# A two-layer gated attention stack: head pairs on partition halves, encoder sums by token

### What is the reference?

```python
# layer 0, cross attention over the context, 16 heads of 8 channels
qn, kn = l2norm(q), l2norm(k)                       # q of x, k and v of ctx
attn = einsum('bhqd,bhkd->bhqk', qn, kn) ** 2       # squared scores, no softmax
out = einsum('bhqk,bhkd->bqhd', attn, v).reshape(B, S, 128) @ Wo.T + bo
# layer 0, feed-forward with inputs and weights quantized to fp4 and back
# layer 1, masked cross attention with one head
# layer 1, encoder layer, 16 heads of 8, then 8 experts, the best two by gate
probs = softmax(einsum('bqhd,bkhd->bhqk', q, k) * 8 ** -0.5)
src = norm(src + einsum('bhqk,bkhd->bqhd', probs, v).reshape(B, S, 128) @ Wo + bo)
w = top2(softmax(src @ gW + gb))                    # token x expert
y = einsum('ne,end->nd', w, relu(src @ W1[e] + b1[e]) @ W2[e] + b2[e])
```

### What was edited?

- **First attention, by pairs.** Keys and values are made apart in `a_kv`: keys as before (four matmuls, now of 128 columns), values in 16 matmuls with 64 columns of weights (the context of one batch) and 64 moving columns (the even or the odd heads), so that the value of an even head lies on partitions 0 to 63 and that of an odd one on 64 to 127. A new helper `paired` replaces `scores` in `a_s0` and `a_sh`: partition half h holds the heads of parity h, in 16 matmuls of 128 moving columns per tile instead of 8 of 256; the loop over the 32-channel row groups is the outer one. `a_av` keeps its 16 matmuls per tile and gives its result in the plain channel order (`oT0` instead of `oX`), so `a_o0` is four matmuls of 128 columns with the plainly transposed `woT`; `wox` and its spreading go.
- **Encoder sums by token.** The stationary operand of `s_av` is now PT4 (64 columns) and `vz4` moves, 18 columns a head pair: 16 values and two columns of ones that give the row sums (set once in `s_w`); 16 matmuls per tile instead of 32, `ones4` goes. `s_o` takes 32 reciprocals per partition for two tiles and divides by token into `o4`. A new stage `s_ot` transposes `o4` (four transposes into B1, a copy by ScalarE to `oT4`) before `s_o4`.
- **Gates.** `s_gt` is one transpose of 32 columns instead of four; `e_bias` is one matmul of 512 columns with a block-diagonal `b2_s`, loaded in four pieces behind a new memset of GpSimd (`p_b2`).
- **Order.** All lists of `ORDER` are new. TensorE's has 384 dummy transposes instead of 462; `a_wo` stands first in it. SP's list begins `c_m:0 a_c:0 l_1:0 a_x:0 a_c:1 c_m:1 a_x:1 a_c:2 a_x:2 l_e:0 c_m:2`: `l_1` stands ahead of x and context of group 2, `l_e` behind the x of group 4.

```diff
-        vz0 = sb("vz0", [T * Q4, Q4, 48])
+        vz0 = sb("vz0", [TB * Q4, 2, 32])
...
-        oX = sb("oX", [T, 2, S])
+        oT0 = sb("oT0", [N])
...
-        vz4 = sb("vz4", [TB * Q4, 2, 32])
+        VW = 2 * HD + 2
+        vz4 = sb("vz4", [TB, PAIRS, VW]); o4 = sb("o4", [T, P])
...
-                    sp.dma_start(b2_s[0:E, :], b2).then_inc(ld_e, 16)
+                    sp.wait_ge(p_b2, 1)
+                    for t in range(T):
+                        sp.dma_start(b2_s[E * t:E * t + E, t, :], b2).then_inc(ld_e, 16)
...
+                pl.memset(b2_s[:], 0.0).then_inc(p_b2, 1)
...
-                    copy(wo2[:], A1[:].rearrange("p (w n) -> p w n", w=4)).then_inc(free["A1"], 1)
+                    copy(woT[:], A1[:, 0:P]).then_inc(free["A1"], 1)
...
+                def s_ot(g, k):
+                    filled(act, "s_ot", g)
+                    filled(act, "s_o4", g - 1)
+                    if g == 0:
+                        filled(act, "a_o0", OTHER[0])
+                    copy(oT4[:], B1[:]).then_inc(free["B1"], 1)
...
-                    copy(wT[0:E], B2[0:E, 512:1024]).then_inc(free["B2"], 1)
+                    copy(wT[0:T * E], B2[0:T * E, 512:512 + P]).then_inc(free["B2"], 1)
...
-                    ve.memset(wox[:], 0.0).then_inc(vset, 1)
                     ve.wait_ge(setup, 4)
-                    ve.tensor_reduce(headmask[:], ident[:].rearrange("p (r j d) -> p j r d", r=Q4, j=Q4), AX.XY, ALU.add)
-                    ve.wait_ge(ld_o, 16 * LOADS_O)
-                    ve.wait_ge(vset, 3)
-                    for b in range(2):
-                        for w in range(2):
-                            last = ve.tensor_copy(
-                                wox[:, 2 * b + w].rearrange("p (c h x d) -> p c h x d", c=Q4, h=2, x=2)[:, :, :, b, :],
-                                raw0[:, 3].rearrange("p (c w h d) -> p c w h d", c=Q4, w=2, h=2)[:, :, w])
-                    last.then_inc(vset, 1)
+                    ve.tensor_reduce(headmask[:], ident[:].rearrange("p (r j d) -> p j r d", r=Q4, j=Q4), AX.XY, ALU.add)\
+                        .then_inc(vset, 1)
...
-                    ve.memset(ones4[:], 0.0).then_inc(vset, 1)
-                    ve.wait_ge(vset, 6)
+                    ve.wait_ge(setup, 7)
                     for h in range(2):
-                        for pair in range(2):
-                            at = 16 * pair + 8 * h
-                            ve.memset(ones4[64 * h:64 * h + 64, pair, at:at + HD], 1.0).then_inc(vset, 1)
+                        ve.memset(vz4[64 * h:64 * h + 64, :, :, 2 * HD + h], 1.0).then_inc(vset, 1)
...
-                    ve.reciprocal(rc4[:], B1[:, N // 2:N]).then_inc(v_rc, 1)
+                    sums = B1[:, 0:2 * PAIRS * VW].rearrange("p (x n) -> p x n", n=VW)
+                    ve.reciprocal(rc4[:], sums[:, :, 2 * HD:VW]).then_inc(v_rc, 1)
                     ve.wait_ge(v_rc, 2 * g + p + 1)
-                    ve.tensor_tensor(oT4[:, N // 2 * p:N // 2 * p + N // 2], B1[:, 0:N // 2], rc4[:], ALU.mult)\
+                    if p == 0:
+                        filled(ve, "s_ot", g - 1)
+                    ve.tensor_tensor(o4[:, 2 * p:2 * p + 2, :].rearrange("p t (r h d) -> p (t r) h d", h=2, d=HD),
+                                     sums[:, :, 0:2 * HD].rearrange("p x (h d) -> p x h d", d=HD), rep(rc4[:], 3, HD), ALU.mult)\
...
-                    pe.wait_ge(vset, 4)
+                    pe.wait_ge(ld_o, 16 * LOADS_O)
                     claim(pe, "a_wo", g)
-                    turned(A1, wox).then_inc(full["A1"], 1)
+                    pe.transpose(A1[:, 0:P], raw0[:, 3, :], ident[:]).then_inc(full["A1"], 1)
...
-                        last = mm(of(g, "A2")[:, 2 * P * t:2 * P * t + 2 * P], cT[:, g % 2, P * t:P * t + P],
-                                  w0T[:, 1:3, :].rearrange("p w n -> p (w n)"))
+                        mm(of(g, "A2")[:, P * t:P * t + P], cT[:, g % 2, P * t:P * t + P], w0T[:, 1, :])
+                    for tb in range(TB):
+                        for h in range(2):
+                            last = mm(of(g, "A2")[64 * h:64 * h + 64, 512 + S * tb:512 + S * tb + S], cT[:, g % 2, S * tb:S * tb + S],
+                                      w0T[:, 2, :].rearrange("p (r h d) -> p r h d", h=2, d=HD)[:, :, h, :])
...
+                def paired(R, t, stationary, moving, rows_):
+                    for r in rows_:
+                        rng = slice(32 * r, 32 * r + 32)
+                        at = 512 * (r % 2) + 256 * (r // 2)
+                        for b in range(2):
+                            tb = 2 * t + b
+                            for h in range(2):
+                                last = mm(R[64 * h:64 * h + 64, at + 2 * S * b:at + 2 * S * b + 2 * S],
+                                          stationary[rng, S * tb:S * tb + S],
+                                          moving[rng, tb].rearrange("p (q h) s -> p q h s", h=2)[:, :, h, :])
...
-                    scores(of(g, "A2"), t, of(g, "kT0"), of(g, "hT0"), (0, 1)).then_inc(p_row0, 1)
+                    paired(of(g, "A2"), t, of(g, "kT0"), of(g, "hT0"), (0, 1)).then_inc(p_row0, 1)
...
-                    scores(of(g, "A2"), t, of(g, "kT0"), of(g, "hT0"), (2, 3)).then_inc(full[bank_of("a_s0", g)], 1)
+                    paired(of(g, "A2"), t, of(g, "kT0"), of(g, "hT0"), (2, 3)).then_inc(full[bank_of("a_s0", g)], 1)
...
-                    for w in range(2):
-                        for h2 in range(2):
+                    for b in range(2):
+                        for q in range(2):
                             for c in range(Q4):
-                                n = 2 * w + h2
-                                last = mm(of(g, "A1")[32 * c:32 * c + 32, P * t + S * w:P * t + S * w + S],
-                                          of(g, "vz0")[:, Q4 * t + c].rearrange("p x d -> p (x d)")[:, 48 * n - 16 * h2:48 * n - 16 * h2 + 32],
-                                          of(g, "A0")[:, t % 2, head_at(Q4 * c + n):head_at(Q4 * c + n) + S], h2 == 0, h2 == 1)
+                                at = 512 * (c % 2) + 256 * (c // 2) + 2 * S * b + S * q
+                                last = mm(of(g, "A1")[32 * c:32 * c + 32, P * t + S * b:P * t + S * b + S],
+                                          of(g, "vz0")[:, Q4 * (2 * t + b) + c, q, :], of(g, "A0")[:, t % 2, at:at + S], q == 0, q == 1)
...
-                                last = mm(of(g, "A2")[64 * b:64 * b + 64, P * t:P * t + P], of(g, "oX")[:, t, w, :], wo2[:, 2 * b + w, :],
-                                          w == 0, w == 1)
+                        last = mm(of(g, "A2")[:, P * t:P * t + P], of(g, "oT0")[:, P * t:P * t + P], woT[:])
...
-                    for side in range(2):
+                        pe.wait_ge(vset, 6)
+                    for pr in range(PAIRS):
                         for b in range(2):
-                            at = 256 * side + P * (t % 2) + S * b
-                            for q in range(2):
-                                for c in range(Q4):
-                                    pr = 2 * c + q
-                                    last = mm(B1[32 * c:32 * c + 32, at:at + S],
-                                              ones4[:, q, :] if side else vz4[:, Q4 * (2 * t + b) + c, q, :],
-                                              PT4[:, P * pr + S * b:P * pr + S * b + S], q == 0, q == 1)
+                            at = VW * (PAIRS * (t % 2) + pr)
+                            last = mm(B1[64 * b:64 * b + 64, at:at + VW], PT4[:, P * pr + S * b:P * pr + S * b + S],
+                                      vz4[:, 2 * t + b, pr, :])
                     if t % 2:
                         last.then_inc(full["B1"], 1)
 
+                def s_ot(g, k):
+                    freed(pe, "s_av", g, 2)
+                    claim(pe, "s_ot", g)
+                    turned(B1, o4).then_inc(full["B1"], 1)
...
-                        last = pe.transpose(B2[0:E, 512 + P * t:512 + P * t + P], wgt[:, g % 2, t, :], ident[:])
-                    last.then_inc(full["B2"], 1)
+                    pe.transpose(B2[0:T * E, 512:512 + P], wgt[:, g % 2].rearrange("p t e -> p (t e)"), ident[:])\
+                        .then_inc(full["B2"], 1)
...
-                        last = mm(Y[:, P * t:P * t + P], wT[0:E, P * t:P * t + P], b2_s[0:E, :])
-                    last.then_inc(full["Y"], 1)
+                    mm(Y[:], wT[0:T * E, :], flat(b2_s[0:T * E])).then_inc(full["Y"], 1)
...
-        w.20:0 a_ctx:0 w.5:0 a_w:0 w.16:0 a_ctx:1 a_kv:0 a_wo:0 w.27:0 a_n1t:0 w.23:0 a_q:0 w.29:0 f_wd:0 w.11:0
-        a_kv:1 w.10:0 a_kt:0 a_qt:0 w.22:0 a_s0.0:0 a_sh.0:0 w.8:0 a_s0.1:0 a_sh.1:0 a_av.0:0 a_n1t:1 a_s0.2:0
-        a_sh.2:0 a_av.1:0 a_s0.3:0 a_sh.3:0 a_av.2:0 a_av.3:0 a_q:1 a_o0:0 w.65:0 a_n1t:2 f_w:0 w.15:0 f_qxt:0 w.5:0
...
+        w.20:0 a_wo:0 a_w:0 w.7:0 a_ctx:0 w.5:0 a_kv:0 a_ctx:1 w.10:0 a_n1t:0 w.5:0 a_q:0 w.18:0 a_kv:1 w.24:0
```

(19 more changed lines are left out.)

345 lines of the change are left out of this document (162 added, 183 removed).

### What does the profiler show before the change?

The page is one execution under the profiler, slowest core; times in us unless marked ns, Lnnn a source line. Parts: engine busy times, 40 slices in busy tenths (PEclk is TensorE's granted clock), DMA queues, the critical chain, the costliest instruction groups (busy, mean ns, idle before and its releaser), DMA issues.

```text
span 742.0 us, 18995 instructions
## 1 busy us (share of the span) xinstructions
PE 693.6 (93%) x7998; PEld 497.9 (67%) x7998; DVE 536.1 (72%) x1150; ACT 412.1 (56%) x680; POOL 213.1 (29%) x544
## 2 busy tenths in 40 slices
PE   6988899998999999999999999999999999998983
PEld 5867586586567766766777667666776677666652
DVE  3806667898789777997888887888778765555522
ACT  1444546655755776648565666576646465634331
POOL 7012051065123313342335213060513134003302
PEclk8999999999999999999999999999999999999998
DMA  4430001000000000100000000000000000000000
GB/s 121 125 92 1 2 15 37 2 2 16 2 23 16 1 2 2 38 15 2 9 15 16 1 2 2 23 2 10 10 7 2 2 15 2 1 2 2 15 14 15
DMA packets 23971, 12.65 MB, mean 17 GB/s; under 512 B 6408, under 2 KB 23376, under 8 KB 23888
## 3 DMA queue, kind: packets, MB, share of 16 engines
q1 hardware_dynamic: 21840, 10.51, 5.2%
q10 hardware_dynamic: 2048, 0.94, 0.5%
HBM read 9.35 MB, written 2.10 MB: 15 GB/s over the span
## 4 chain that ended last, share of the span: by engine, by line
PE 75%; DVE 13%; ACT 4%; POOL 4%; issue 2%; DMA 1%; POOLq 0%; DVEq 0%
PE B L909 17%; PE A L909 17%; PE Y L909 16%; PE H L909 14%; PE B L1155 4%; PE B L913 2%; PE H L918 2%; PE A L913 2%; ACT pool L423 1%; DMA cin<-in_ctx_dram 1%; ACT xn L428 1%; POOL hs L344 1%; DVE stats L633 1%; PE A L1051 1%; DVE pool L886 1%
## 5 line engine op out<-in xcount | busy, mean ns | idle before, releaser
L909 PE MATMUL H<-xmT,w_s 128*128 128x512 f32 x256 | 137.1, 617 | 7.0 <-ACT pool L423 7.0
L423 ACT ACTIVATE pool<-H,b_s 128x512 f32<-128x512 f32 x128 | 87.6, 684 | 92.5 <-PE H L909 92.2
L334 POOL TENSOR_TENSOR hs<-stats 128x4 f32<-128x4 f32 x48 | 13.9, 289 | 429.8 <-DVE stats L633 429.7
L909 PEld LDWEIGHTS Y<-w_s,pool 128*128 128x128 f32 x1024 | 121.2, 192 | 21.0 <-issue 17.6
L909 PE MATMUL Y<-w_s,pool 128*128 128x128 f32 x1024 | 127.0, 277 | 2.3 <-DVE pool L886 1.4
L886 DVE SCALAR_TENSOR_TENSOR pool<-Y,wgt,pool 128x128 f32<-128x128 f32 x256 | 71.9, 343 | 52.4 <-PE Y L909 52.1
L909 PEld LDWEIGHTS H<-xmT,w_s 128*128 128x128 f32 x256 | 39.3, 189 | 32.5 <-ACT pool L423 18.0
L918 PE MATMUL H<-ident 128*128 128x128 f32 x462 | 58.1, 278 | 1.7 <-POOL ident L321 1.7
L827 DVE TENSOR_REDUCE mx<-B 128x16 f32<-128x1024 f32 x32 | 39.1, 1222 | 24.3 <-PE B L909 24.2
L918 PEld LDWEIGHTS H<-ident 128*128 128x128 f32 x462 | 52.6, 143 | 5.1 <-issue 2.7
L344 POOL TENSOR_TENSOR hs<-hs,mhalf 128x4 f32<-128x4 f32 x48 | 50.2, 1046 | 3.8
(11 more groups left out here) (225 smaller groups left out, 1345.3 us busy)
## 6 DMA issues: line engine op xcount, KB each, us to landing
xin<-in_x_dram SPq DMA_DIRECT2D x8, 256.0 KB, 3.0
out_dram<-xb SPq DMA_DIRECT2D x8, 256.0 KB, 2.4
cin<-in_ctx_dram SPq DMA_DIRECT2D x7, 256.0 KB, 3.6
min_<-in_mask_BxSxS_ik_dram SPq DMA_DIRECT2D x8, 128.0 KB, 2.8
w_s<-in_L_ffn_W_dram SPq DMA_DIRECT2D x1, 1024.0 KB
cin<-in_ctx_dram ACTq DMA_DIRECT2D x1, 256.0 KB, 4.2
hh<-in_L_ffn_w_down_dram ACTq DMA_DIRECT2D x1, 176.0 KB, 4.3
hh<-in_L_ffn_w_gate_dram ACTq DMA_DIRECT2D x2, 64.0 KB, 5.6
```

The costliest lines, as they stand in the source:

```text
L334: pl.tensor_tensor(w[:, 0], st[:, :, 1], st[:, :, 4], ALU.subtract)
L423: return act.activation(dst, source, f, **kw)
L909: return pe.matmul(o, l, r, start=start, stop=stop)
```

### How long did it take before?

| | |
|---|---|
| median of 3 runs | 744.6 us (743.43 to 747.91) |
| the profiled execution's own time | 744.32 us |
| its span in the trace | 742.0 us |
| mean granted clock of TensorE, as a share of full speed | 0.988 |
| busy: TensorE / VectorE / ScalarE / GpSimd | 693.6 / 536.1 / 412.1 / 213.1 us |

### What was predicted before the run?

TensorE was taken to bound the middle, a latency chain through all engines the start; 744.3 less 5 (middle) and 5 (start) gave 734 us. The forecast's own range was 726 to 740; the stated range, rivals included, 725 to 751.

### Did it help?

The edit saved 1.3% of the run time.

Measured: 737.6 us (median, 734.2 to 745.7) against 744.65; the ratio is 0.9866 (95% interval 0.9818 to 0.9915). Two more comparisons of the same kernel gave 0.9924 (0.9893 to 0.9956) and 0.9847 (0.9809 to 0.9885). So the kernel is faster, by 0.8 to 1.5%; 734 was forecast. The ratios leave out executions more than 1.5% above their kernel's fastest, and are not quotients of the medians beside them.

The account below looks back on a forecast made before the run.

Parts of the forecast that it names:

- middle: 190 to 690 us, where TensorE is the limit; edited stages were to save 5 us there.
- The halves of the scores: First attention's scores in `paired`: four tiles still run at once, price per half unchanged, 0.
- -0.66 times eight: Sum of TensorE's savings per group in us, taken for all eight groups: -5 us.
- The start: Before 190 us: new order lists and early Wo bring the first gate matmul 5 us earlier, bounds 0 and -10.
- Wo's early place: Start: Wo, unspread and first, lets group 0 be normalized at about 16 us instead of 21.0.
- The estimate of about 130 us for the experts' load: SP's queue: expert weights wait behind group 4's x until about 130 us, yet land ahead of the experts at about 190.
- VectorE's relief: Smaller reciprocals save VectorE 22.6 us, counted as zero; as a rival, TensorE's waits shrink too, 726 to 730, chance 0.03.
- the chain to s_ot: Encoder: transposes and copy add about 1.2 us, the smaller reciprocal saves 1.4; nothing behind it gets later.
- The last part: After 690 us, last group's experts alternate between TensorE, ScalarE and VectorE; the change touches little there.
- Row groups in succession: Rival: `paired` loses its overlap, +13.8 us (748, chance 0.15) or +27.5 us (761, chance 0.08).
- The weight loads: Rival: s_av's weight loads do not overlap, 1.97 us a block instead of 1.1, +28 us, 762, chance 0.04.

Follow-up runs that it names:

- experts_early: Changed kernel with the load of W1 and W2 (l_e) moved early on SP's queue, to about 25 us; median 738.0 us against 735.7 beside it.
- the sorted s_av: Changed kernel with matmuls of score halves and s_av sorted so each tile's come in a row; 768.0 us, ratio 1.0273 to the kernel before.
- tile_runs: Changed kernel with s_av's matmuls in runs of 2, 4, 8 and 16 passes per tile; blocks took 1.04, 1.07, 1.30 and 1.76 us.

### Why was the prediction right, and where only its total was?

The same accounting over experts_early, whose middle has the stages of the changed kernel, all its lists but SP's, and no low stretch, gives the terms of the sum at one clock. Per group, from TensorE's records between the first experts of group 0 and group 7 (time of each block, idle time apart):

```
                 forecast  measured   how (us, before -> after, blocks)
a_o0               -1.00     -0.96     9.49 -> 4.68, 5
a_kv               +0.16     +0.30     7.28 -> 8.48, 4
a_s0, a_sh          0        +0.23     21.91 -> 23.05, 5 groups
s_gt               -0.33     -0.30     3.24 -> 1.15, 7
e_bias             -0.11     -0.04     7.65 -> 7.36, 7
s_av                0         0.00     29.02 -> 28.98, 28
s_ot               +0.62     +0.47     0 -> 3.28, 7
sum                -0.66     -0.30
```

1. **The mechanisms held.** a_o0 and the gates as priced. s_av at nothing: the halved count bought nothing (29.02 us, then 28.98). With few moving columns a pass costs what its weights' columns make it cost: 0.124 us with 128 columns of weights and 128 moving (experts) and still 0.123 with 128 and 8 (gates), but 0.055 with 64 and 18 in the sorted s_av (1.76/32), and 0.033 where the two column halves overlap. The four tiles of a score half kept running at once, as the earlier trace rows had it.
2. **Terms that were mis-sized.** a_kv: the old block cost 1.82 us from start to start, not the 1.98 of its busy time. s_ot likewise 0.47 instead of 0.62: a busy time includes a tail that the next block covers, and an added block has no old tail to set against it. The halves of the scores grew by 0.03 us each, which was taken as nothing.
3. **A step that failed: -0.66 times eight.** Three of the eight groups have their first attention ahead of 190 us, where TensorE is not the limit; their a_o0 saves nothing there. The middle could give -4.80 + 1.19 + 1.14 - 2.09 - 0.29 - 0.04 + 3.28 = -1.6 us, not -5. It did: 502.1 us before, 500.5 in experts_early. Behind that lie two numbers that were not in the forecast and that nearly cancel: stages that were not edited got 2.6 us cheaper (e_hid alone 1.6), and TensorE's idle time grew by 2.6 us (8.7 to 11.3), for instance 1.37 us ahead of s_n4t:6 and 0.78 ahead of a_s0.0:7. So the middle's 1.6 us equal the sum of the edited stages only because these two cancel, which is luck. Why the unedited blocks got cheaper was not tested; what stands behind each of them changed with the lists.
4. **The start gave more than forecast, in part for another reason.** -5 at the first gate matmul was the forecast, and nothing further behind it. At that matmul the profiles without a low stretch between 20 and 64 us show -4.4 (68.7 to 64.3), the two with stretches -0.5 and +0.3; the kernel before has one such stretch in its 68.7 (granted clock 0.63 from 48 to 52 us). With the 1.6 us by which experts_early's two profiles differ for one stretch, I estimate -3 at one clock. Wo's early place, the first reason given, is at most 1.4 us of it at the scaling. The larger part lies behind the gate matmul and was not in the forecast: from there to the first expert it is 119.9 us in the kernel before and 114.9 in experts_early, with no low stretch in either, and 114.5 with the old stages in the new lists. At the first expert -4.8, -1.3 and +0.4 are what three profiles show with their low stretches in them, -9.3 and -7.8 what experts_early shows with none and one. The estimate of about 130 us for the experts' load was right (131), and that it lands early enough too; that TensorE would stop while it runs, as in five of eight profiles, was not seen.
5. **VectorE's relief** counted as nothing, as put; and the chain to s_ot stayed short only through the small reciprocal, as put: with the large one TensorE waits 2.0 us, in three groups. The middle gets 3.4 us longer by it (500.5 to 503.9), so what VectorE's load does apart from that chain is 1.4 us at most.
6. **The last part** was left out rightly: 37.3 us from group 7's first expert to its last block, before and after, except in the profile of the changed kernel with 0.50 at 692 us (40.3).
7. **The rivals.** Row groups in succession did not come, but its bound may have been near: if row groups hold no more than column halves, a fifth pass on a tile would have set it off. The Trainium skill ("TensorE: Matmul & The Clock Gate", Part 3) has matmuls start strictly in order. The scores and s_av disagree up to three waiting passes a tile, and tile_runs shows where order takes over (1.30 us for runs of eight passes). The weight loads overlapped, 1.04 us against the 1.97 of that rival; sorted by tile they cost 1.76.

So the total came out by two errors of opposite sign, 3 to 4 us each: less from the middle (-1.6 for -5), more from the start (-7.8 to -9.3 for -5). That is luck in the parts, though the 9 us at like clock are what their sum said. The lower clock, which the forecast left as it stood in the profile before (0.988), took a part of it back in most executions.

### What carries over to other kernels?

Before a per-group saving is multiplied by the groups, ask in which stretch each group's stage runs: where the engine is not the limit, it saves nothing. Change the stages and a list that was laid out in advance for them together, and judge neither alone (+1.3% and 0% here, about -1% together). Where single times scatter with the granted clock, compare executions of like clock (about 9 us apart here, where the medians were 4 to 10). Where small matmuls share TensorE, let the tile change at least every four passes.
